# Attention's VectorE and ScalarE loops: one group of four heads per turn in place of two

**Profile.** One profiled execution on the slowest core, in us unless ns is written; L12 is line 12 of the kernel. 1 busy time (PEld: TensorE's weight loads), 2 busy tenths in 40 slices (PEclk: granted clock), 3 DMA queues, 4 the chain that ended last, 5 costly groups with the idle time before them and its releaser, 6 DMA issues. The chain is left out here.

```text
span 1319.4 us, 34572 instructions
## 1 busy us (share of the span) xinstructions
PE 1183.6 (90%) x7400; PEld 786.5 (60%) x7401; DVE 886.1 (67%) x2898; ACT 589.4 (45%) x1547; POOL 643.8 (49%) x696
## 2 busy tenths in 40 slices
PE   5777659979999999999999999689988989889989
PEld 3444336758888888888888877244443434334447
DVE  5787639855555555555555545679977979779843
ACT  3344415533333333333333333146655656556553
POOL 1333402137655555555555552547747556565720
PEclk9898979989999999999999999689988989889899
DMA  3677760028877777777877897636656456464513
GB/s 120 177 189 184 185 187 25 1 56 260 239 226 234 221 227 238 222 223 228 232 234 223 213 165 132 163 101 155 159 124 164 116 125 160 124 153 116 137 53 121
DMA packets 150511, 218.22 MB, mean 165 GB/s; under 512 B 22817, under 2 KB 123169, under 8 KB 150434
## 3 DMA queue, kind: packets, MB, share of 16 engines
q1 hardware_dynamic: 122786, 131.38, 33.6%
q0 software_dynamic: 27648, 86.02, 28.2%
HBM read 247.46 MB, written 70.26 MB: 241 GB/s over the span
## 5 line engine op out<-in xcount | busy, mean ns | idle before, releaser
L851 POOL DMA_INDIRECT xb<-token_rows,idx_ring_x x320 | 303.2, 947 | 218.3 <-issue 110.9
L878 PE MATMUL psum<-wb,xTe 128*128 x1280 | 332.9, 383 | 1.3 <-ACT xTe L925 0.7
L1312 ACT ACTIVATE pT<-psum 128x384 f32<-128x384 f32 (+1 forms) x512 | 219.2, 465 | 187.4 <-PE psum L1189 182.9
L1467 POOL DMA_INDIRECT yg<-expert_rows,idx_ring x256 | 254.4, 994 | 98.0 <-issue 72.1
L1369 DVE CUSTOM_DVE_ANT_0 masked<-psum,mask_q 128x384 f32<-128x384 f32 (+1 forms) x512 | 250.3, 520 | 62.8 <-issue 30.8
L878 PEld LDWEIGHTS psum<-wb,xTe 128*128 128x128 f32 x1280 | 219.3, 191 | 19.9 <-issue 1.8
L1196 PE MATMUL psum<-qk 96*128 96x384 bf16 (+1 forms) x512 | 172.8, 340 | 32.9 <-DVE nmax L1369 22.4
L891 PE MATMUL psum<-wb,aT 128*128 x640 | 195.9, 388 | 2.2 <-issue 0.2
L925 ACT COPY xTe<-psum 128x256 f32<-128x256 f32 x320 | 119.1, 372 | 164.6 <-PE psum L870 160.8
L966 DVE COPY aT<-psum 128x128 f32<-128x128 f32 x320 | 93.1, 291 | 145.4 <-PE psum L884 145.3
L1204 PE MATMUL psum<-qk 98*128 98x384 bf16 (+1 forms) x512 | 169.1, 332 | 13.7 <-DMA qk<-nmaxT 12.8
(11 more groups left out here) (140 smaller groups left out, 1299.9 us busy)
## 6 DMA issues: line engine op xcount, KB each, us to landing
wb<-in_w_exp SPq DMA_DIRECT2D x320, 384.0 KB
expert_rows<-ys SPq DMA_DIRECT2D x320, 128.0 KB
qk<-q_stacks SPq DMA_DIRECT2D x32, 384.0 KB
q_stacks<-parts SPq DMA_DIRECT2D x32, 192.0 KB, 2.8
k_parts<-parts SPq DMA_DIRECT2D x32, 192.0 KB, 2.8
qk<-k_parts SPq DMA_DIRECT2D x32, 192.0 KB
token_rows<-rows SPq DMA_DIRECT2D x8, 640.0 KB, 3.3
xb<-token_rows,idx_ring_x POOLq DMA_INDIRECT x320, 3.2
```

Source lines behind the costliest of these rows:

```text
L851: nc.gpsimd.indirect_dma_start(out=xb[:, r, :], out_offset=None, in_=rows_d, in_offset=bass.IndirectOffsetOnAxis(ap=idx_ring[:, q, r:r + 1 ...
L878: last = nc.tensor.matmul(banks[GU + r % 2][:, 0:2 * I], xT[:, r % 2, h, :], wb[:, bass.ds(at + h * 2 * I, 2 * I)], start=(h == 0), stop=( ...
L1312: nc.scalar.activation(pT[:, (j % 2) * HG + hh, 0:(hi - lo) * P], key_bank(j, hh)[:, 0:(hi - lo) * P], ACT.Exp).then_inc(p_ready, 1)
L1467: nc.gpsimd.indirect_dma_start(out=yg[:, h, k, :], out_offset=None, in_=y_d, in_offset=bass.IndirectOffsetOnAxis(ap=idx_ring[:, h, k:k + 1 ...
```

**Timings so far.**

| what | before |
| --- | --- |
| median of 3 runs | 1322.25 us |
| profiled execution | 1321.25 us, span 1319.4 us |
| TensorE (PE) busy in the span | 1183.6 us (90%), mean granted clock 0.943 |
| VectorE (DVE) busy | 886.1 us (67%) |
| ScalarE (ACT) busy | 589.4 us (45%) |
| 954 to 958 us: PE busy, granted clock | 3.69 of 4.00 us, 1.00 |
| 958 to 962 us: PE busy, granted clock | 2.38 of 4.00 us, 0.69 |
| 962 to 966 us: PE busy, granted clock | 1.44 of 4.00 us, 0.50 |
| 966 to 970 us: PE busy, granted clock | 4.00 of 4.00 us, 0.53 |
| 970 to 974 us: PE busy, granted clock | 4.00 of 4.00 us, 1.00 |
| DMA packets of the queue "q14 instruction", 958.6 to 962 us | 2 |
| the same, 430 to 480 us (experts) | 0 |

**Task.**

```python
# x: (4, 1024, 256); 16 heads of 16; 64 experts, 8 chosen per token
xn = _layernorm(x, axis=-1)
# attention
q, k, v = heads(split(einsum('btc,oc->bto', xn, w_qkv)))
attn = einsum('bhqd,bhkd->bhqk', q, k) / sqrt(DK)
attn = where(abs(idx[None, :] - idx[:, None]) > 128, -1e9, attn)
out = einsum('bhqk,bhkd->bhqd', softmax(attn), v) @ w_proj.T
# experts
affinity = sigmoid(xn @ router_w); top_w, top_idx = top 8, normalised
shared = (silu(xn @ shared_gate_w) * (xn @ shared_up_w)) @ shared_down_w
routed = sum over chosen e of top_w * ((silu(xn @ gate[e]) * (xn @ up[e])) @ down[e])
result = x + out + shared + routed
```

**Change tried.** VectorE and ScalarE get a loop of their own in attention: group 0 written out, a hardware loop over groups 1 to 14 with one group in its body (14 turns, 13 jumps back), group 15 written out. TensorE and the DMA-issuing engine (SyncE) keep `every`. What is computed, and in which order on each engine, stays the same.

```diff
+    def one_by_one(engine, group):
+        group(0)
+        with engine.Fori(1, NG - 1) as g:
+            group(g)
+        group(NG - 1)
...
         # ScalarE
-            def group(g, b, q):
+            def group(g):
...
-            every(act, group)
+            one_by_one(act, group)
...
         # VectorE
-            def group(g, b, q):
+            def group(g):
...
-            every(dve, group)
+            one_by_one(dve, group)
```

**Outcome.** The kernel now needs 2.2% less time.

| what | before | after |
| --- | --- | --- |
| median (8 runs each) | 1319.46 us (1312.89 to 1322.4) | 1289.88 us (1288.6 to 1293.08) |
| profiled execution | 1321.25 us, span 1319.4 us | 1287.22 us, span 1285.4 us |
| TensorE: mean granted clock | 0.943 | 0.965 |
| VectorE busy in the span | 886.1 us (67%) | 884.5 us (69%) |
| code packets of q14, whole run | 54 | 24 |

The ratio is 0.9781, with a 95% interval of 0.9761 to 0.9802: the kernel is 2.2% faster, some 29.6 us by the medians. 1302 us had been forecast.

What follows compares the result with a forecast made beforehand. TensorE was taken to set attention's pace, VectorE close behind. Five jumps at 6.8 us gave 34 us, less 8 us for DMA waits and 6 us for 13 new jumps: 20 us gained, 1302 us, range 1286 to 1332 us.

Steps and rivals of the forecast that it cites:

- A body of two groups is loaded again, one of one group stays: VectorE's attention loop: a two-group body is loaded again at every jump; one group, about the experts' length, stays.
- Five jumps cost 34 us, 6.8 us each: VectorE's jumps back in attention: each costs the kernel about 6.8 us, five cost 34 us, the gain before deductions.
- 8 us stay behind as waits for the DMA of the maxima: TensorE at VectorE's five jumps: waits for the maxima's DMA remain, so 5 x 1.5 = 8 us come off the gain.
- The 13 new jumps cost about 6 us: VectorE's one-group loop: up to 1.0 us a jump, about half reaching TensorE through three banks, 6 us off the gain.
- ScalarE's loop counts for nothing: ScalarE in attention: it waits for TensorE throughout, so its loop change was given no effect.
- The rival, that a body of one group is loaded again too (1377 us),: VectorE's one-group loop: eight more jumps at 6.8 us cost 54 us, giving 1377 us; slower had chance 0.22.

**Why the prediction was right.**

**The main cause.** VectorE's loop body of two groups, 343 instructions, was loaded anew at each of its five jumps back. VectorE stood still for 5.1 to 6.1 us each time, and TensorE, at most three entries ahead of it, stood still too, and its granted clock was 0.50 to 0.69 of full speed for some 12 us around the first of them (958 to 970 us). The body of one group, 173 instructions, stays in place: 24 packets of code between 958 and 1200 us became none, and VectorE's standing still with nothing to wait for fell from 30.8 to 1.7 us. The change on VectorE alone gave the whole gain, as far as can be told (1290.7 us, ratio 0.9733 to 0.9838; 1289.88 us with both engines). The strongest evidence that it is the loading: the kernel before, with both of its loops of two groups as they were and 90 harmless instructions put ahead of VectorE's loop, took 1289.51 us, 2.6% less than before (0.9703 to 0.9776), and its packets in that stretch also fell from 24 to none. Neither the number of groups in the body, nor the number of jumps, nor their meeting with those of other engines, nor work at the loop's head can explain that; only the place of the code changed.

**"A body of two groups is loaded again, one of one group stays": right, but its reason was half the truth.** The experts' loop (164 instructions, 1.0 us a turn, no code moved in 50 us) was a good yardstick for a body of 173. But length is not all. A body of 343 instructions is loaded again or not according to where it begins: untouched it stood still for 5.7 us at a jump, with 40 instructions ahead for 4.7 us (1313.17 us in all), with 90 ahead for 0.2 us at most. What fits all runs is that VectorE's code comes in pieces of 8 KB, some 128 instructions; that the next piece is asked for on entering one; and that four stay. Up to 257 instructions reach into at most three pieces wherever they begin, and 343 do only where they begin in the first 42 of a piece's 128 (3 x 128 - 343 = 41). That four stay is inferred from these runs and was not measured by itself, and no body between 173 and 343 instructions was tried on VectorE. In the Trainium skill, the page "Runtime: NRT & Kernel Launch", section "Instruction fetch mechanics", says that a taken branch whose target is not in the window of loaded code forces a DMA fetch before execution goes on; the 24 packets and the standstills agree. The same section of the Trainium skill also gives most engines 32 KiB, which four pieces of 8 KB would be, but in two blocks of 16 KiB (256 instructions). Here the packets of this queue are of 8 KB (24 packets, 0.20 MB), and two such blocks do not fit the runs. A body of 343 would stay wherever it begins in the first 170 of one (2 x 256 - 343 = 169). The loop stayed when 90 instructions later and not when 0 or 40 later, which puts its beginning at 170 to 215. In one more kernel VectorE's loop of two groups began one group, or 118 instructions, earlier; it would then begin at 52 to 97 and stay, but VectorE stood still six times (1319.29 us). If the next block were asked for on entering one, no body of 343 could stay in two blocks at all, and with 90 ahead it did.

**"Five jumps cost 34 us, 6.8 us each": about right.** Over the loop the interval with a jump was 30.4 to 31.4 us, 31.0 us in the mean, against 23.85 us a group after the change: 7.1 us more. But the group between two standstills took 23.2 us, 0.7 us less than the loop's own pace; why was not tried. Together a jump cost (31.0 + 23.2) - 2 x 23.85 = 6.5 us. The copies of these ten groups are 270.79 us apart before and 238.53 us after, 32.3 us less. One jump costs the kernel more than VectorE's standstill of 5.7 us; that TensorE then runs for some microseconds at 0.50 to 0.53 of its speed, where it is at 1.00 after the change, fits this.

**"8 us stay behind as waits for the DMA of the maxima": the step that failed most.** The waits were where the prediction had them, and they stayed: five of the seven before the change were at the jumps, 7.7 us together (9.0 us in all), and after it there are eleven, of 0.2 to 1.4 us, 9.3 us in all. But they were not to be taken off. The undisturbed interval of 23.8 us, against which the jump had been priced, has such a wait inside it already (the first of these lines of the kernel before; the second is the one at the first jump):

```profile
934.79 0.28 PE L1204 MATMUL psum<-qk 98*128 98x256 bf16 x1 [0.91 <-DMA qk<-nmaxT]
...
959.62 0.39 PE L1204 MATMUL psum<-qk 98*128 98x256 bf16 x1 [1.92 <-DMA qk<-nmaxT]
```

So the 6.8 us were what a jump costs beyond a group with its usual wait, and the wait was counted twice.

**"The 13 new jumps cost about 6 us": wrong, no such cost showed.** A group takes 23.85 us after the change, as the undisturbed interval did before it (23.81 us). The kernel of before with 90 instructions ahead, with its five jumps and no standstill, takes (1197.24 - 907.40) / 12 = 24.15 us a group by the same copies, no less. VectorE's "issue" is 1.7 us in all after the change, three times 0.6 us. By whole times the two are 1289.51 us with five jumps and 1289.88 us with 13, but each beside its own runs of the kernel before (ratios 0.9739 and 0.9781, whose intervals overlap), so a cost of a few microseconds is not excluded.

**The range held, the forecast of 1302 us was 12 us too high.** The two terms taken off, 8 and 6 us, were nothing that shows, and the gross gain was 32 us and not 34. That makes the 12 us, over the ten groups of the trace. By the medians the gain was 29.6 us where 20 us were forecast, and the rest lies in the kernel before, whose median was 1319.46 us over eight runs and 1322.25 us over the three that the forecast started from.

**"ScalarE's loop counts for nothing": right.** With ScalarE's loop put back to two groups the time was 1290.7 us. ScalarE's code has no queue in these traces, so whether it was loaded again is not known; its body of two groups is 186 instructions, about as long as VectorE's of one.

**The rival, that a body of one group is loaded again too (1377 us),** did not come true at any of three places that were tried: 0, 50 and 100 instructions further on gave 1289.88, 1292.26 and 1290.28 us.

**The rival, that the standstill comes from all engines jumping at once,** falls as the main cause. In the kernel of before with 90 instructions ahead all four engines jump within 2.3 us of each other, and there is no standstill (1289.51 us). With VectorE's jumps moved by one group, where TensorE and SyncE do not jump (ScalarE still does), six standstills of 4.2 to 5.5 us remained, and 1319.29 us. They were about 1 us shorter. A load of the piece behind the loop that is still under way when VectorE jumps would explain the longer ones of the kernel before. Its packet starts 0.1 us before the jump there (standstill 5.7 us in the mean), 0.2 to 0.6 us before it with the jumps moved (4.7 us), and 2.2 to 2.8 us with 40 instructions ahead (4.7 us). That was not tried by itself, and the meeting of the jumps may have a part in the length.

**What to carry to other kernels.**

When an engine stands still for microseconds once in a turn of a hardware loop, and the profile names nothing that it waits for, look at the packets of the instruction queues in that stretch before looking at data. If code is moved at every turn, shorten the body until it stays in place (here 173 instructions in place of 343; that eight more jumps cost anything did not show), on the one engine whose standstill others wait for. Beware of judging such a change by a kernel whose loop lies just across a limit: 90 idle instructions ahead of the loop did as much as the change. So an edit ahead of a long loop can move the time by 2.6% for no reason of its own, while the short body stayed at all three places that were tried.

**What the runs showed of the hardware that was not expected.**

- The place of a loop in the engine's program decides: one and the same body of 343 instructions took 1323.62, 1313.17 and 1289.51 us with 0, 40 and 90 instructions ahead of it.
- TensorE's loop body in attention is longer and is not loaded again. It is 482 instructions in the program, and a turn of it has 1028 records in the trace (435 weight loads, 435 matmuls and 158 of the sequencer). The packets of 16 KB in queue q8 seem to be its code, since they come about every 12 us while it runs through code for the first time; they end at 956 us, and there is none from 958 to 1200 us in the kernel before. In the Trainium skill, the section "Instruction fetch mechanics" of "Runtime: NRT & Kernel Launch" gives TensorE room for 2048 instructions; that the long body stays agrees.
- The loads of code are small (five packets of 8 KB in 54 us), and the wait for one is long: 4.4 us from the last work to the next, with 40 instructions ahead, where no other piece seems to be under way (its packet came at 955.5 us, the one waited for at 960.0 us), and 5.1 to 6.1 us in the kernel before.
